# A transformer decoder layer on one core: the transposes of the probabilities in the second stage, each split at token 64 into two row tiles that write two PSUM banks

### Which function is being tuned?

```python
q = layernorm(latents) @ Wq            # per sequence: 128 tokens, 16 heads of 64
k, v = split(layernorm(context) @ Wkv) # per sequence: 77 context rows
attn = clip(einsum('bhnd,bhsd->bhns', q, k) * D ** -0.5, -11, 11)
attn = softmax(attn, axis=-1)          # (64, 16, 128, 77): the probabilities
out = einsum('bhns,bhsd->bhnd', attn, v)
x = x + out @ Wo + bo
```

### What was edited?

Each transpose of 128 tokens by 77 columns becomes two, one of tokens 0 to 63 and one of tokens 64 to 127, each with a 64 by 64 part of the identity. The first writes bank 5, the second bank 6, and a bank now holds half of the tokens of two batches. So a half of `pt_part` waits once, at its start, until both copies before it are done, instead of once for each batch. ScalarE still makes two copies of 77x512 for two batches, but the first waits until both batches are transposed. A semaphore `pt_begun`, on which nothing waits, is incremented at the start of each half.

```diff
+            S_HALVES = (slice(0, S // 2), slice(S // 2, S))
...
+            pt_begun = bsem("pt_begun")
...
                     def pt_part(q, v, bs, begin):
 
+
                         pe.wait_ge(p_ready, v + 1)
+                        if not (begin and bs[0] == 0):
+                            pe.wait_ge(pt_ev, GB * v + bs[0])
+                        pe.sem_inc(pt_begun, 1)
                         for b in bs:
-                            if not (begin and b < 2):
-                                pe.wait_ge(pt_ev, GB * v + b - 1)
                             for i in range(QH):
-                                mm = pe.transpose(PS[0:C, P_PT + b % 2, i * S:(i + 1) * S],
-                                                  e[:, q % 2, b, i * C:(i + 1) * C], ident[:])
+                                c = ((b % 2) * QH + i) * (S // 2)
+                                for t, r in enumerate(S_HALVES):
+                                    mm = pe.transpose(PS[0:C, P_PT + t, c:c + S // 2], e[r, q % 2, b, i * C:(i + 1) * C],
+                                                      ident[r, r])
                             mm.then_inc(pt_mm, 1)
...
-                    pt_part(NQ - 1, U - 1, range(GB), False)
+                    pt_part(NQ - 1, U - 1, (0, 1), False)
+                    pt_part(NQ - 1, U - 1, (2, 3), False)
...
                     def pt_ev_part(v, bs):
-                        for b in bs:
-                            act.wait_ge(pt_mm, GB * v + b + 1)
-                            copy(pt[:, b], PS[0:C, P_PT + b % 2, :].rearrange("c (h s) -> c h s", s=S), pt_ev)
+                        for b in bs[::2]:
+                            act.wait_ge(pt_mm, GB * v + b + 2)
+                            for t, r in enumerate(S_HALVES):
+                                copy(pt[:, b:b + 2, :, r].rearrange("c b h s -> c (b h) s"),
+                                     PS[0:C, P_PT + t, :].rearrange("c (x s) -> c x s", s=S // 2), pt_ev)
```

### What did one profiled run look like?

The page is one execution under the profiler, slowest core; times in us unless marked ns, Lnnn a source line. Parts: engine busy times, 40 slices in busy tenths (PEclk is TensorE's granted clock), DMA queues, the critical chain, the costliest instruction groups (busy, mean ns, idle before and its releaser), DMA issues. The chain is left out here.

```text
span 1466.7 us, 38395 instructions
## 1 busy us (share of the span) xinstructions
PE 1427.4 (97%) x14081; PEld 1211.4 (83%) x14081; DVE 1026.1 (70%) x2450; ACT 1032.3 (70%) x2098; POOL 438.6 (30%) x331
## 2 busy tenths in 40 slices
PE   7999999999999999999989999999999999999996
PEld 6788888888888888888868888888888888889885
DVE  4776767767677776767657777777777777777763
ACT  6767666676667766676637777777777777777773
POOL 1222222222222222222223433343434334243411
PEclk9999999999999999999989999999999999999998
DMA  7200000000000000000001111111011111101110
GB/s 232 71 2 0 0 0 0 0 0 0 0 0 0 0 0 0 0 0 0 1 1 36 36 36 38 34 36 40 24 42 36 42 34 36 38 24 41 37 41 21
DMA packets 32668, 35.85 MB, mean 24 GB/s; under 512 B 3131, under 2 KB 20475, under 8 KB 32635
## 3 DMA queue, kind: packets, MB, share of 16 engines
q1 hardware_dynamic: 32475, 35.37, 8.0%
q10 hardware_dynamic: 160, 0.03, 0.0%
HBM read 11.01 MB, written 4.19 MB: 10 GB/s over the span
## 5 line engine op out<-in xcount | busy, mean ns | idle before, releaser
L674 POOL TENSOR_TENSOR a_fq<-a_e_q,a_r_q 128x512 f32<-128x512 f32 x128 | 164.4, 1284 | 542.0 <-ACT a_e_q L556 542.0
L954 POOL TENSOR_TENSOR b_e<-b_e,b_rsum 128x1232 f32<-128x1232 f32 x64 | 143.9, 2249 | 438.6 <-DVE b_rsum L1339 438.6
L553 ACT ACTIVATE a_r_q<-PS 128x512 f32<-128x512 f32 x128 | 76.6, 598 | 220.0 <-PE PS L337 219.9
L729 DVE TENSOR_TENSOR a_ot_lo<-PS,a_ot_hi 128x512 fp32r<-128x512 f32 x128 | 88.5, 691 | 181.9 <-ACT a_ot_hi L575 181.8
L712 DVE TENSOR_TENSOR a_am<-PS,causal 128x512 f32<-128x512 f32 x256 | 164.2, 683 | 9.7 <-PE PS L412 9.0
L1167 ACT ACTIVATE b_pt<-PS 77x512 f32<-77x512 f32 x256 | 137.8, 590 | 40.7 <-PE PS L1059 40.3
L412 PEld LDWEIGHTS PS<-a_fq,a_fk 64*128 64x128 f32 x2048 | 124.6, 187 | 40.4 <-issue 40.4
L412 PE MATMUL PS<-a_fq,a_fk 64*128 64x128 f32 x2048 | 149.1, 285 | 0.1
L423 PE MATMUL PS<-a_v,a_am 128*64 128x65 f32 x4096 | 147.6, 225 | 0.2 <-DVE a_on L724 0.2
L1324 DVE TENSOR_TENSOR b_ot_lo<-PS,b_ot_hi 128x512 fp32r<-128x512 f32 x128 | 82.4, 684 | 87.7 <-ACT b_ot_hi L1167 87.7
L1317 DVE TENSOR_TENSOR b_g_lo<-PS,b_g_hi 128x308 fp32r<-128x308 f32 x256 | 112.2, 474 | 44.2 <-ACT b_g_hi L1167 43.5
(11 more groups left out here) (191 smaller groups left out, 3574.8 us busy)
## 6 DMA issues: line engine op xcount, KB each, us to landing
b_v<-b_v_rows SPq DMA_DIRECT2D x64, 154.0 KB
out_x<-X SPq DMA_DIRECT2D x16, 256.0 KB, 2.3
b_v<-b_v_rows SPq DMA_DIRECT2D x32, 104.0 KB
b_v<-b_v_rows SPq DMA_DIRECT2D x32, 102.0 KB
CX<-in_ctx SPq DMA_DIRECT2D x1, 2464.0 KB
b_v<-b_v_rows SPq DMA_DIRECT2D x32, 52.0 KB
b_v<-b_v_rows SPq DMA_DIRECT2D x32, 50.0 KB
X<-in_x SPq DMA_DIRECT2D x1, 768.0 KB, 10.0
```

The costliest lines, as they stand in the source:

```text
L674: pool.tensor_tensor(fq[:, p % 2], e_q[:], r_q[:], ALU.add).then_inc(fq_done, 1)
L954: pool.tensor_tensor(rows, rows, rsum[:].broadcast_to([128, GB * QH, C]), ALU.mult)\
```

### How fast was the old version?

| what | value |
|---|---|
| time, median of 3 runs | 1468.37 us |
| time of the profiled execution | 1468.37 us |
| its span | 1466.7 us |
| mean granted TensorE clock | 0.993 |
| TensorE matmul busy (PE) | 1427.4 us (97%) |
| TensorE weight load busy (PEld) | 1211.4 us (83%) |
| VectorE (DVE), ScalarE (ACT), GpSimd (POOL) busy | 1026.1, 1032.3, 438.6 us |
| transposes of the probabilities, L1059, 1024 of them | 133.2 us busy, mean 273 ns of one |
| their copies out of PSUM, L1167 `b_pt`, 256 of them | 137.8 us busy, mean 590 ns of one |
| matmuls with the values, L1068, 2048 of them | 129.5 us busy, mean 277 ns of one |

### What happened to the run time?

The kernel now needs 1.6% more time.

The changed kernel takes 1493.05 us (median of 4, 1492.01 to 1493.75) against 1468.53 us of the kernel before in the same comparison: a ratio of 1.0164, 95% interval 1.0152 to 1.0176, so 24.5 us slower. The profiled execution has a span of 1490.9 us.

The account below looks back on a forecast made before the run. TensorE was taken to bound the second stage. 0.4 us saved in each of 32 units (quarters 0 and 2), nothing in quarters 1 and 3: 1468 less 13, or 1455 us, range 1438 to 1474 us.

Parts of the forecast that it names:

- TensorE bounds the stage, and waits can take a saving back: Second stage: TensorE works nearly without a gap, so what its stream loses shortens the span unless a wait takes it back.
- A pair of row tiles takes 50 to 72 ns, so a half of the transposes saves some 0.3 us: Each of 128 halves of a unit's transposes: about 0.3 us saved, against 99 ns per whole transpose; at most 38 us.
- In quarters 0 and 2 the late copies cost 0.2 us behind the second half, and 0.4 us a unit stays: Values' matmuls find copies started only after both batches, 0.2 us; 0.4 us saved in each of 32 units, 13 us.
- In quarters 1 and 3, where little work lies between the halves, the saving goes into the wait for both copies, and nothing is left: Second half could start at 1014.63, now waits for both copies until about 1015.0; no saving left.
- ScalarE and VectorE do as much as before: The work of ScalarE and VectorE was claimed unchanged, with no term of its own in the sum.
- The strongest way to the other side: Increment heading each half, with longer waits, breaks weight prefetch: 0.16 us in 128 halves, 20 against 13 us, 1475 us; slower: 0.20.

### Why was the prediction wrong?

It forecast 1455 us, 13 us faster; the kernel came out 24.5 us slower. (A unit is four heads, a quarter of the sixteen, of four sequences, the batches; 64 units follow one another. In each, TensorE transposes the probabilities in two halves with other matmuls between them, ScalarE copies them out, and the values' matmuls read the copies.) The main cause is the coarser hand-over from TensorE to ScalarE. A bank now holds half the tokens of two batches, so no copy can begin until both are transposed, and no half of a unit's transposes (eight of them, two batches) can begin until two copies are done. The kernel before with only its copies held back in this way took 1501.3 us, 32 us more; with TensorE's coarse waits as well 1510.3 us, 41 us more; with the increment too 1509.9 us. The split then gives 17 us back, and 1493.05 us is what is left: 1469 + 32 + 9 - 17 = 1493.

Two steps of the prediction failed: it put the saving of the split at 0.3 us in every half and the two ends of a run of row tiles at nothing, and it let the copies start when they had started before.

Point by point:

- *TensorE bounds the stage, and waits can take a saving back.* Right: TensorE's busy time is 1429.3 us, 1427.4 before, and the loss is 22 us more of idle time.
- *A pair of row tiles takes 50 to 72 ns, so a half of the transposes saves some 0.3 us.* The pair was right, partly by luck, since its 72 ns came from column tiles: inside a run a pair starts 69 ns behind the last, a whole transpose 109. What was left out is the ends. The first pair comes 0.09 us later behind the scores (0.85 to 0.94 us), the second pair 0.05 us later than the others, and the projection starts 163 ns behind the last pair, 29 ns behind a whole transpose. So scores and first half take 1.64 us as before, and nothing is gained. The second half keeps 0.27 us (0.97 to 0.70), since the values' matmuls, in column tiles, start after a pause in either kernel (203 ns behind the last whole transpose, 177 behind the last pair); of this 0.12 us goes to its own late start behind the projection. The unit gains about 0.16 us from the split in quarters 0 and 2, not 0.6.
- *In quarters 0 and 2 the late copies cost 0.2 us behind the second half, and 0.4 us a unit stays.* The cost was named, and mis-sized: the run of the values' matmuls grew by 0.36 us (1.90 to 2.26). With the 0.16 us of the split a unit there loses 0.21 us; the forecast was a gain of 0.4. This is 20 us of the miss, 32 units by 0.61: some 14 us by the saving that the ends of the runs took back, 5 us by the late copies.
- *In quarters 1 and 3, where little work lies between the halves, the saving goes into the wait for both copies, and nothing is left.* This step failed in its start time. It let the first copy start when it did before, 0.64 us after the transposes began, so that the second half could start 1.74 us after the first. But a copy that waits for two batches starts 0.81 us after (1020.89 to 1021.70), with ScalarE idle, and the second half followed 1.99 us after the first; before, it followed after 1.37. The work between grew by 0.52 us in quarter 1 and 0.79 us in quarter 3, and the cost that was foreseen only behind quarters 0 and 2, the values waiting for late copies, falls on quarter 1 as well. With all its other steps a unit lost 0.61 us in quarter 1 and 0.29 in quarter 3, some 14 us in 16 groups, where the forecast had zero.
- *ScalarE and VectorE do as much as before.* Right, and beside the point: the copies take 589 ns (590 before), but when they can start has changed.
- *The strongest way to the other side: the increment breaks the loading of weights ahead, 0.16 us a half, 1475 us.* The wrong rival, and no row shows its 0.16 us. With the increment alone the kernel took 1468.85 us, a ratio of 1.000. A late start is there, but the row tiles make it: with increment and waits moved away it stayed at 0.09 us.

Giving the second half of the transposes two banks of its own took away the wait of TensorE for two copies and brought the kernel to 1485.5 us, still 16 us above the kernel before. So two more banks do not repair it: the values still wait for late copies (2.27 us), and TensorE's waits ahead of the next scores for the low parts of the result grew from 6.5 to 14.0 us. A copy batch by batch out of the two banks was not tried; TensorE would then write a bank while ScalarE reads it, and what that does no run here shows.

The Trainium skill says in "TensorEngine Tiling (Array Packing)", PSUM Bottleneck, that tiling speeds up TensorE but not the evacuation of PSUM, and under Gotcha 1 that different row tiles write to different banks. This case's traces agree on the first: the copies stay at 589 ns (590 before). The second no run here tests; the kernel keeps to it, and with it the hand-over became coarse.

### What carries over to other kernels?

When row tiles put the halves of one result into two banks, ask first what a consumer may start on, and when: here it had been one batch, it became two, and this cost 41 us against the 17 us that the tiles saved. Price the hand-over from the consumer's own timeline, with its new start time, on every later wait (the next buffer, the next matmul, the next scores), before the saving on the producer is counted. Count both ends of a run of another tile shape as well as the step inside it: eight pairs saved 0.23 us from their first start to their last, and the late start and the late leaving took 0.22 us of it.

### What did the runs show of the hardware?

- Inside a run, a pair of 64-row, 64-column transposes side by side comes every 69 ns; the whole transpose of 128 rows and 128 columns that it replaces comes every 109 ns. Over a half of eight, up to the next matmul on all rows, it is 0.70 and 0.79 us.
- A run of row tiles behind matmuls on all rows starts about 0.09 us late, whether or not an increment or a wait stands there (steps of 0.94 against 0.85 us). The matmul on all rows behind it starts 163 ns after the last pair, and 29 ns after a whole transpose.
- A run of column tiles starts 203 ns behind the last whole transpose and 177 ns behind the last pair of row tiles, in both cases well over the step inside the run ahead of it (109 and 69 ns). The pause in the weight loads is 0.16 us behind whole transposes and 0.07 us behind row tiles; only the first is listed below.
- A semaphore increment on TensorE's own queue, 127 times in the kernel before, costs nothing that can be measured (ratio 1.000, 0.999 to 1.001); the trace then has 710 semaphore instructions on TensorE, 681 without, so most increments seem to ride on a wait that was there.

Lines of the waits views, from 700 us on, of the kernel before and then of the kernel after (us in total, times, longest):

```profile
PEld PS L1068 <- issue: 12.6, 78, 0.2
```

```profile
ACT b_pt L1174 <- PE PS L1065: 68.3, 113, 2.7
PEld PS L1065 <- issue: 50.7, 128, 1.3
...
PEld PS L1074 <- ACT b_pt L1174: 19.5, 48, 1.3
...
PEld PS L1074 <- issue: 2.5, 15, 0.2
```

In the second, the 48 waits of the values' weights for the copies are new but for one (0.9 us before), and the 128 of the row tiles hold both their late start and the wait for two copies.
